# A twelve-stage transformer kernel: VectorE's pieces of an equality matrix and the first norm are laid out anew around stage 0

### What does this kernel compute?

```python
x = x + _L0_attn_ref(_layernorm(x), W_Q, W_K, W_V, W_O, b_Q, b_K, b_V, b_O)   # stage 0: causal attention, 16 heads of 128
x = x + _L0_xattn_ref(_layernorm(x), ctx_2048, mask_SxS2, mask_BxS2, ...)     # stage 1: masked cross attention
x = x + _L0_ffn_ref(_layernorm(x), gate_w, W, atoms, expert_atom_weights, importance, mask_idx)  # stage 2: experts
...
```

### What was edited?

The pieces of the equality matrix leave the place behind the output add. One is now made after the copy of the values, and one between the row maxima and the reciprocal; in the first of the eight units these places hold the conversion of the indices and the masks of stage 1. The last unit makes four pieces before its output add. TensorE waits once for all 16 pieces. The first norm is made in two parts, sequences 0 and 1, and then 2 to 7; the second part's statistics, rows and transposes lie inside the start of stage 0's attention, and so does the addition of the output bias. The loads come in another order: two sequences of `x`, the constants, wq and wk with their biases, wv and its part of the bias, then the rest of `x`, the output bias and wo.

```diff
+        parts0 = ((0, 2), (2, B))
+        xn8 = work[:, 5120:7168].rearrange("p (r n) -> p r n", r=B)
+        def dve_norm_stats(part):
+            first, end = parts0[part]
+            here = slice(first, end)
+            for b in range(first, end):
+                dve_stats(b)
...
+            dve.scalar_tensor_tensor(var, sq, 0.25, var, ALU.mult, ALU.add).then_inc(var_ready.sem, 1)
+        def dve_norm_rows(part):
+            first, end = parts0[part]
+            dve.wait_ge(std_ready.sem, std_ready.at(part + 1))
+            dve.reciprocal(stat[:, 2, first:end], stat[:, 5, first:end]).then_inc(dve_own, V.up())
+            dve.wait_ge(dve_own, V.now())
+            for b in range(first, end):
+                dve.tensor_scalar(xn8[:, b, :], x[:, b, :], stat[:, 0, b:b + 1], stat[:, 2, b:b + 1], ALU.subtract,
+                                  ALU.mult).then_inc(xn_ready.sem, 1)
+        def act_norm_part(part):
+            first, end = parts0[part]
+            act.wait_ge(var_ready.sem, var_ready.at(part + 1))
+            act.activation(stat[:, 5, first:end], stat[:, 1, first:end], ACT.Sqrt).then_inc(std_ready.sem, 1)
+            for b in range(first, end, 2):
+                act.wait_ge(xnt_ready.sem, xnt_ready.at(b + 2))
+                act.activation(xnT[:, :, b * P:(b + 2) * P].rearrange("p c (u t) -> p u c t", u=2),
+                               psum[3 + b // 2 % 2][:, :].rearrange("p (u c t) -> p u c t", u=2, c=DC), ACT.Copy
+                               ).then_inc(xnt_done.sem, 2)
+        def pe_norm_part(part):
...
+                for u in range(2):
+                    pe.wait_ge(xn_ready.sem, xn_ready.at(b + u + 1))
+                    for k in range(DC):
...
+                last.then_inc(xnt_ready.sem, 2)
 # pe_attn128, project
                 if s == 0 and n == 0:
-                    pe.wait_ge(loaded[f"w0_{g // 2}"], 16 * 4)
+                    pe.wait_ge(loaded["w0" if g < 2 else f"w0_{g // 2}"], 16 * (4 if g < 2 else 5))
 # pe_attn128, values
+                if s == 0 and g == 0:
+                    pe.wait_ge(loaded["w0_0"], 16 * 4)
 # pe_attn128, after the first unit's scores
+            if s == 0:
+                pe_norm_part(1)
+                pe.wait_ge(xnt_done.sem, xnt_done.at(B))
 # dve_attn128
             if s == 0:
-                dve.wait_ge(loaded["w0"], 16 * 4)
+                dve.wait_ge(loaded["x"], 16)
+                dve_norm_stats(1)
...
+                fills = last and s == 0 and builds
+                if fills:
+                    dve_slot_early(g)
                 if scored:
                     dve_max(u + c.near, near % 2, 4, c.scale)
+                    if fills:
+                        dve_slot_late(g)
                     dve_recip(u + c.near, near % 2, 4)
+                elif fills:
+                    dve_slot_late(g)
...
             for u in range(c.lead):
...
                 copy_values(u, u)
+            if s == 0:
+                dve_norm_rows(1)
             for u in range(c.near):
                 dve_max(u, u, 4, c.scale)
+                if s == 0:
+                    add_bias(0, 2)
                 dve_recip(u, u, 4)
+            if s == 0:
+                add_bias(2, B - 2)
+                dve.wait_ge(dve_own, V.now())
 # dve_slot_step
-                dve.wait_ge(loaded["w2"], 16 * 7)
-                dve.tensor_copy(index_f, index_all).then_inc(dve_own, V.up())
...
-            dve_equal(g)
-            dve_equal(8 + g)
+        def dve_slot_early(g):
+            if g == 0:
+                dve.wait_ge(loaded["w2"], 16 * 7)
+                dve.tensor_copy(index_f, index_all).then_inc(dve_own, V.up())
+            else:
+                dve_equal(g - 1)
+            if g == 7:
+                dve_equal(7)
+                dve_equal(14)
+                dve_equal(15)
+        def dve_slot_late(g):
+            if g == 0:
+                dve_masks()
+            elif g < 7:
+                dve_equal(7 + g)
 # pe_slot_sums
+            pe.wait_ge(equal_ready, CH)
             for i in range(CH):
-                pe.wait_ge(equal_ready, 2 * (i % 8) + 1 + i // 8)
 # loads
-            load("x", (x[:, :, :], D["x"].rearrange("b t d -> t b d")))
-            load("const", (ident[:, :], "ident"), (xn4[:, 0, 0:P], "causal"))
+            load("const", (x[:, 0:2, :], by_token[:, 0:2, :]), (ident[:, :], "ident"), (xn4[:, 0, 0:P], "causal"))
             if 0 in stages:
                 for g in range(4):
                     cols = slice(g * 512, (g + 1) * 512)
-                    for dst, name in ((s0.wq, "wq0"), (s0.wk, "wk0"), (s0.wv, "wv0")):
-                        sp.dma_start(dst[:, :, cols], D[name][:, :, cols]).then_inc(loaded[f"w0_{g}"], 16)
+                    landed = f"w0_{g}"
+                    first = "w0" if g == 0 else landed
+                    load(first, (s0.wq[:, :, cols], D["wq0"][:, :, cols]), (s0.wk[:, :, cols], D["wk0"][:, :, cols]))
                     if g == 0:
-                        load("w0", (s0.bq, "bqT"), (s0.bk, "bkT"), (s0.bo, every("bo0")), (s0.bv, every("bv0")))
-                    sp.dma_start(s0.wo[:, 4 * g:4 * g + 4, :], D["wo0"][:, 4 * g:4 * g + 4, :]).then_inc(loaded[f"w0_{g}"], 16)
+                        load(first, (s0.bq, "bqT"), (s0.bk, "bkT"))
+                    load(landed, (s0.wv[:, :, cols], D["wv0"][:, :, cols]),
+                         (s0.bv[:, cols], D["bv0"][cols].partition_broadcast(P)))
+                    if g == 0:
+                        load("x", (x[:, 2:B, :], by_token[:, 2:B, :]))
+                        load(landed, (s0.bo, every("bo0")))
+                    load(landed, (s0.wo[:, 4 * g:4 * g + 4, :], D["wo0"][:, 4 * g:4 * g + 4, :]))
```

More of the change, by code:

```diff
@@ L306, in dve_norm @@
                                       ALU.subtract, ALU.mult).then_inc(xn_ready.sem, 1)
+        parts0 = ((0, 2), (2, B))
[5 more added lines that the diff above has]
+                dve_stats(b)
+            mean, var, rstd, diff, sq, std = (stat[:, k, here] for k in range(6))
+            even, odd = bn[:, here, 0:3], bn[:, here, 3:6]
+            dve.wait_ge(dve_own, V.now())
+            dve.tensor_tensor(diff, even[:, :, 1], odd[:, :, 1], ALU.subtract).then_inc(dve_own, V.up())
+            dve.tensor_tensor(mean, even[:, :, 1], odd[:, :, 1], ALU.add).then_inc(dve_own, V.up())
+            dve.tensor_tensor(var, even[:, :, 2], odd[:, :, 2], ALU.add).then_inc(dve_own, V.up())
+            dve.wait_ge(dve_own, V.now())
+            dve.tensor_tensor(sq, diff, diff, ALU.mult).then_inc(dve_own, V.up())
+            dve.tensor_scalar(mean, mean, 0.5, None, ALU.mult).then_inc(dve_own, V.up())
+            dve.tensor_scalar(var, var, 1.0 / DM, EPS, ALU.mult, ALU.add).then_inc(dve_own, V.up())
+            dve.wait_ge(dve_own, V.now())
+            dve.scalar_tensor_tensor(var, sq, 0.25, var, ALU.mult, ALU.add).then_inc(var_ready.sem, 1)
@@ new lines, in dve_norm_first @@
+        def dve_norm_first(part):
+            dve_norm_stats(part)
+            dve_norm_rows(part)
+        def act_norm_part(part):
[7 more added lines that the diff above has]
+                               ).then_inc(xnt_done.sem, 2)
@@ new lines, in pe_norm_part @@
+        def pe_norm_part(part):
+            first, end = parts0[part]
+            for b in range(first, end, 2):
+                pe.wait_ge(xnt_done.sem, xnt_done.at(b - 2))
+                for u in range(2):
+                    pe.wait_ge(xn_ready.sem, xn_ready.at(b + u + 1))
+                    for k in range(DC):
+                        at = u * DM + k * P
+                        last = pe.transpose(psum[3 + b // 2 % 2][:, at:at + P], xn8[:, b + u, k * P:(k + 1) * P], ident[:, :])
+                last.then_inc(xnt_ready.sem, 2)
@@ L501, in pe_attn128, with dve_masks, add_bias @@
                 step(B // c.ns - 1, g, last=True)
+        def dve_masks():
+            dve.wait_ge(loaded["w1"], 16 * 10)
+            dve.tensor_tensor(mask16[:, :, :], row_mask[:, :, :], pair_mask[:, :].unsqueeze(1).to_broadcast([P, B, P]),
+                              ALU.max).then_inc(dve_own, V.up())
+            dve.wait_ge(dve_own, V.now())
+            dve.tensor_scalar(mask16[:, :, :], mask16[:, :, :], NEG, None, ALU.mult).then_inc(aux2_ready.sem, 1)
         def dve_attn128(s, c):
             if s == 0:
-                dve.wait_ge(loaded["w0"], 16 * 4)
+                dve.wait_ge(loaded["x"], 16)
+                dve_norm_stats(1)
             elif c.rope:
                 dve.wait_ge(loaded[c.w], 16 * c.nw)
[L508 to L512, removed]
+            def add_bias(first, n):
+                seqs = x[:, first:first + n, :]
+                dve.wait_ge(xn_ready.sem, xn_ready.at(first + n))
+                dve.tensor_tensor(seqs, seqs, c.bo.unsqueeze(1).to_broadcast([P, n, DM]), ALU.add).then_inc(dve_own, V.up())
             def qk(n, g):
@@ L579, in step @@
                     dve_stats(b * c.ns, c.ns)
```

(35 more changed lines are left out.)

### Where does the old version spend its time?

How to read it: one execution, slowest core, us unless ns; L and a number is a source line. 1 busy time by engine, 2 the same in 40 slices (tenths; PEclk the granted TensorE clock), 3 DMA queues, 4 the chain that set the end, 5 groups by cost and what they waited for, 6 DMA issues and landing times.

```text
span 2108.0 us, 33550 instructions
## 1 busy us (share of the span) xinstructions
PE 1904.8 (90%) x11343; PEld 1489.6 (71%) x11343; DVE 1109.9 (53%) x2089; ACT 738.4 (35%) x2820; POOL 451.0 (21%) x500
## 2 busy tenths in 40 slices
PE   7999986998989849997999899999989975979998
PEld 6999975555455535556999789889769973656775
DVE  4444556676657656544666544444431128785444
ACT  2222212675047633223555422222223323552222
POOL 0111101422011111112343311111012210112773
PEclk9999989999979979998999999999989996898999
DMA  9000001010020001103000030000045536000333
GB/s 339 8 0 0 0 1 47 2 42 1 0 103 1 2 16 34 41 0 160 1 0 0 2 158 1 0 0 0 9 162 176 185 116 213 1 1 28 102 104 123
DMA packets 40311, 114.82 MB, mean 54 GB/s; under 512 B 8014, under 2 KB 21526, under 8 KB 33942
## 3 DMA queue, kind: packets, MB, share of 16 engines
q1 hardware_dynamic: 32966, 94.90, 12.7%
q0 software_dynamic: 7232, 18.43, 2.7%
HBM read 98.82 MB, written 14.48 MB: 54 GB/s over the span
## 4 chain that ended last, share of the span: by engine, by line
PE 79%; DVE 10%; issue 4%; ACT 4%; DMA 1%; POOL 1%; DVEq 0%; SPq 0%; POOLq 0%; ACTq 0%
PE bank L427 13%; PE bank L485 8%; PE bank L436 6%; PE bank L1407 5%; PE bank L474 5%; PE bank L449 4%; PE bank L1563 4%; PE bank L1576 4%; PE bank L704 4%; PE bank L1345 3%; PE bank L1916 3%; PE bank L1386 3%; PE bank L763 3%; ACT work L890 2%; PE bank L388 2%
## 5 line engine op out<-in xcount | busy, mean ns | idle before, releaser
L381 POOL TENSOR_TENSOR work<-work,small 128x512 f32<-128x512 f32 x98 | 101.9, 1039 | 659.2 <-DVE small L375 659.2
L427 PE MATMUL bank<-work,arena_a 128*128 128x256 f32 x1024 | 235.9, 384 | 2.9 <-issue 2.2
L427 PEld LDWEIGHTS bank<-work,arena_a 128*128 128x128 f32 x1024 | 197.3, 193 | 30.7 <-issue 2.6
L615 ACT ACTIVATE work<-bank 128x512 f32<-128x512 f32 x96 | 57.3, 597 | 422.1 <-PE bank L474 422.1
L890 ACT ACTIVATE work<-bank,small 128x128 f32<-128x128 f32 x512 | 179.7, 382 | 67.6 <-DVE small L715 67.5
L369 ACT ACTIVATE work<-bank,small 128x128 f32<-128x128 f32 x392 | 138.5, 365 | 159.6 <-DVE small L362 159.6
L704 PE MATMUL bank<-ident,work 128*128 128x128 f32 x768 | 111.0, 291 | 25.4 <-ACT work L1013 11.4
L715 DVE TENSOR_REDUCE small<-bank 128x8 f32<-128x1024 f32 (+1 forms) x96 | 117.2, 1222 | 27.4 <-PE bank L763 24.9
L485 PE MATMUL bank<-arena_a,work 128*128 128x256 f32 x512 | 128.0, 394 | 1.4 <-ACT work L615 1.4
L704 PEld LDWEIGHTS bank<-ident,work 128*128 128x128 f32 x768 | 90.7, 149 | 50.3 <-ACT work L1013 23.7
L436 PE MATMUL bank<-arena_a,work 128*128 128x256 f32 x512 | 121.1, 380 | 0.0
(11 more groups left out here) (345 smaller groups left out, 3694.8 us busy)
## 6 DMA issues: line engine op xcount, KB each, us to landing
arena_a<-in_fc SPq DMA_DIRECT2D x23, 1028.0 KB, 4.8
arena_b<-in_fc SPq DMA_DIRECT2D x8, 1024.0 KB, 11.7
arena_a<-pairs SPq DMA_DIRECT2D x24, 256.0 KB, 5.1
arena_a<-in_w13e SPq DMA_DIRECT2D x4, 1408.0 KB
arena_a<-in_codes SPq DMA_DIRECT2D x8, 384.0 KB, 3.0
arena_a<-in_scales SPq DMA_DIRECT2D x8, 384.0 KB, 3.6
arena_b<-in_w2e SPq DMA_DIRECT2D x2, 1408.0 KB
arena_a<-in_wq SPq DMA_DIRECT2D x4, 512.0 KB, 10.1
```

What stands on the lines that cost most here:

```text
L381: pool.tensor_tensor(probs, probs, rsum[:, r, 0:nh].unsqueeze(2).to_broadcast([P, nh, w]), ALU.mult).then_inc(probs_ready.sem, 1)
L427: last = pe.matmul(PJ[n][:, j * nt:(j + 1) * nt], w[:, k, h * P:(h + 1) * P], v[:, k, :], start=(k == 0), stop=(k == DC - 1))
```

### What were the times without the change?

| what | value |
| --- | --- |
| median of three runs | 2111.81 us (2102.28 to 2112.59) |
| the profiled execution's own time | 2109.82 us |
| its span in the profile | 2108.0 us |
| TensorE matmuls busy | 1904.8 us, 90% of the span |
| VectorE busy | 1109.9 us, 53% |
| ScalarE busy | 738.4 us, 35% |
| GpSimd busy | 451.0 us, 21% |
| share of the chain that ended last, by engine | PE 79%, DVE 10%, issue 4%, ACT 4%, DMA 1%, POOL 1% |
| mean granted TensorE clock | 0.948 of full speed |

### Faster or slower?

Run time went down by 0.72%.

The changed kernel took 2094.16 us, the median of nine runs (2086.93 to 2100.01), against 2111.99 us (2102.28 to 2115.23) for the kernel before: a ratio of 0.9928, 95% interval 0.9911 to 0.9944. The ratio is worth 15 us; the two medians lie 17.8 us apart. The profiled execution took 2086.93 us, with a span of 2085.1 us and a mean clock of 0.953.

The account below looks back on a forecast made before the run. TensorE was taken to set stage 0's time, held back in the last pass by VectorE's pieces; 5 + 6 + 4.5 + 3 = 18.5 us off 2111.8 gave 2093 us, 8 times in 10 between 2083 and 2102.

Parts of the forecast that it names:

- 5 us in the last pass's first round: Stage 0's last pass: pieces moved into VectorE's waits give back 5 us of a 14.42 us round.
- 6 us in the other rounds of that pass: Later rounds of stage 0's last pass: pieces in VectorE's waits nearly fit, giving back 6 us together.
- the low clock of those stretches: Last pass's later rounds, clocks of 0.86 and 0.92: slow-clock stretches that stay were named as a way to miss.
- 4.5 us at the boundary to stage 1: Stage 0's end: 5.8 us of VectorE work moves ahead, TensorE's slot sums become the limit, so 4.5 us counted.
- 3 us at the start: Kernel start: first projection near 10 us, not 17.98; with more work before unit 1's projection, 3 of 8 us counted.
- The slower case that was named: Start leaves TensorE at 0.86 clock for one looping pass, 12 us; pieces delay rounds, 24 us; about 2129 us; slower 0.03.

Follow-up runs that it names:

- the new start alone: The changed kernel with the equality pieces, index conversion and masks put back where they lay before; 2115.52 us, ratio 1.0020 to the kernel before.
- The last pass alone: Against the kernel before: pieces, index conversion and masks laid out as in the changed kernel, first norm and loads left old; 2098.32 us, ratio 0.9941.

### Why was the prediction right in its sum and wrong in its parts?

The main cause of the gain is the place of the equality pieces. Behind the output add of each unit they stood ahead of VectorE's copies of the next projections and of the transposed probabilities, and TensorE's mixing matmuls waited for the latter. In VectorE's waits two pieces a unit are free: the round took 9.34 us, as long as a round of the loop that makes no pieces. The last pass (from the first round that has work behind an output add in it to the last output add, seven of its eight rounds) went from 92.4 to 77.7 us. With only the pieces put behind the add again, and everything else of the change kept, it took 90.3 us and the kernel 0.9986 of the time before (0.9966 to 1.0006), where the whole change had 0.9928 (0.9911 to 0.9944).

The forecast was 2093 us by a sum of 18.5 us; measured were 2094.16 us and a ratio worth 15 us. In the two traces, 17.7 us lie between the kernels when stage 1's transposes begin (360.74 to 343.06). By terms:

- 5 us in the last pass's first round: 5.1 (14.42 to 9.34). Right, and for the reason given.
- 6 us in the other rounds of that pass: 9.7 in this pair of traces. The mechanism was right and the size too small. The forecast counted waits, and of the 9.7 waits are 5.5; the other 4.2 us are the same matmuls in less time, at a higher clock. Over the whole pass TensorE's waits fell by 8.7 us and its matmuls ran 6.0 us shorter (75.99 to 69.94). How much of this the change brings, other traces tell: with the pieces behind the add TensorE was busy 74.3 to 76.0 us in three kernels (mean granted clock 0.87 to 0.89), with them in the waits 69.9 to 70.9 in four (0.91 to 0.92). So the low clock of those stretches, which the prediction named as something that might stay, went in part, and 3 to 6 us came with it. It doesn't follow the waits stretch by stretch: 16 projections behind one and the same wait of 2.5 us took 3.72 us in four traces and 5.2 to 5.4 in three, whatever the place of the pieces. The pair above is a favourable one; in two other kernels with the same layout in these rounds the pass took 80.1 and 80.2 us.
- 4.5 us at the boundary to stage 1: 3.5 (from the last output add to the transposes, 9.70 to 6.19). TensorE's slot sums did become the limit in this trace, as said, and they ran at the lower clock (0.64 over the stretch). Where they ran fast the same stretch took 4.99 us, but there the four pieces of the last unit had outlasted TensorE's output matmuls and held back the last add by 1.6 us. Making the masks early was worth 0.8 us of this at the high clock and, as worked out from those rows, nothing at the low one; the rest is put down to the two pieces that no longer stand behind the last add, which no run took alone.
- 3 us at the start: none, and a loss of 0.6 us in the trace. This is the step that failed. With the new start alone the kernel took 1.0020 of the time before (1.0003 to 1.0036). The forecast saw the first projection go to near 10 us (it came at 10.45, 7.5 earlier) and that more work stood ahead of unit 1's projection, and gave that work 5 us. It asked what came ahead of the second unit and not when it could begin. It hangs on the rest of x, which now lands after the first weights: from its landing to unit 1's projection it was 8.57 to 8.59 us in six traces, so a load at 15.1 gives 23.65, against 24.34 before; it landed between 15.1 and 16.8 us. Then the round was 11.2 us long where it had been 10.0, because VectorE's addition of the bias to six sequences ran into GpSimd's first multiplication, which took 2.46 us and not 1.04. With the whole addition moved into the wait for the exponentials the multiplication took 1.04 us and the round 9.8. The loop's second round began at 34.3 and 36.3 us in two traces with the old start, and at 34.9 to 36.6 in five with the new one as it was forecast.

So the sum held because one term too small by 3.7 us stood beside two too large by 3.6 and 1.0. That they cancel is luck: nothing in the prediction ties them to each other. The slower case that was named, a start that lowers the clock for a whole pass, didn't come: the loop's rounds took 9.35 us in each trace.

Of the two addends that met: the Trainium skill, in "SBUF — State Buffer", section "Who interferes with whom", says that an instruction of VectorE with two inputs in SBUF contends with one of GpSimd that reads SBUF. The trace agrees: with VectorE's addition of x and the bias (both in SBUF) from 26.25 to 27.98 GpSimd's multiplication was 1.4 us longer, while beside copies that read PSUM and one tensor of SBUF it kept its 1.04 us.

What stays open is the last few us of the measured ratio, and what decides which stretches of the pass run at the low clock. The two profiled executions differ by 22.9 us, 5.2 more than the change explains, and the part of the kernel behind it spread over 9.4 us in eight traces in which it was the same. The last pass alone was timed at 0.9941 (0.9918 to 0.9964); it and the whole change overlap, so the times do not tell whether the new start costs or gives anything within the whole. That it gives nothing rests on the new start alone (1.0020) and on the traces.

### What carries over to other kernels?

Work that an engine must do somewhere goes where it waits for something that can't come sooner, in pieces as long as that wait; in front of the copies that free or feed the next engine the same pieces cost, here 10 to 13 us over a pass. Count each wait by itself: the sum of VectorE's waits was the same with two pieces in the first one, and yet the pass took 88.3 us where it had taken 77.7 to 80.1. Look for a wait's length at both levels of the clock: the last unit's four pieces fitted where TensorE ran slowly and overflowed by 1.6 us where it ran fast. When a load order is changed, follow the second unit as well as the first: its start is set by what was moved back. And before a duration in one trace is put down to a change, look at the same rows in the traces that have the change and in those that have not.

### What did the runs show of the hardware that was not expected?

- The same instructions behind the same wait have several durations: 16 projections behind a wait of 2.5 us took 3.72 us in four traces and 5.21, 5.33 and 5.41 in three. In the one trace where that wait was 3.86 us they took 6.38, more than in any of the seven; that the longer wait is the reason is not shown by one run.
- VectorE can be held up beside GpSimd too: next to GpSimd's clearing of two tiles, two of VectorE's operations on 128 x 8 elements (tensor_scalar) took 1.13 and 1.07 us and not 0.16, and were over when the clearing was, at 340.1; the tensor_tensor operations just before them, beside the same clearing, kept their 0.17. In the changed kernel this lies on the way to stage 1's norm:

```profile
337.78 2.27 POOL L991 MEMSET work<- 128x1280 f32 x2 [8.63 <-DVEq L2757]
...
338.95 1.13 DVE L290 TENSOR_SCALAR stat<-stat 128x8 f32<-128x8 f32 x1
339.02 1.07 DVE L291 TENSOR_SCALAR stat<-stat 128x8 f32<-128x8 f32 x1
```
